# Tasks of every engine in a new order: VectorE and GpSimd on one SBUF

## The chip, the cores and the metric

The kernel runs on one core of a Trainium2 chip. The core has five engines with a program each: TensorE (PE in the profile; its weight loads are PEld), VectorE (DVE), ScalarE (ACT), GpSimd (POOL) and SyncE (SP, which issues the DMAs). They meet only through semaphores. The metric is the device time of one execution in microseconds (us), the median of several runs.

## The reference

Sixteen graphs (batches) of 512 nodes with 256 features pass through four residual layers; `adj` is a dense 512x512 matrix for each graph. Ahead of each layer stands a layer norm with a relu.

```python
h = relu(layernorm(x)); x = x + L0(h)   # hypergraph convolution, 256 -> 512 -> 256
h = relu(layernorm(x)); x = x + L1(h)   # attention with 8 heads, plus adj terms
h = relu(layernorm(x)); x = x + L2(h)   # pairwise weights exp(leaky(8*tanh((s_i+s_j)/8)))
h = relu(layernorm(x)); x = x + L3(h)   # relu([h, adj @ h / deg] @ W.T)

# L0: H = (adj != 0); each conv is D^-1 H B^-1 H^T (x W^T) + b,
#     relu and layer norm between the two convs, y + x at the end
# L1: (softmax(q k^T / 8)*0.33 + 0.33*adj + 0.33*exp(-adj)) @ v, then @ W_out + b_out
# L2: A = exp(...) * adj, each row scaled to adj's row sum; A @ x @ w
```

## The kernel before, in words

**Stages and rounds.** The work on one batch is cut into three stages. F is the first two layer norms and L0, up to the first q and k of the attention; A is the attention; B is the rest of L1 (the adj terms and the output projection, gz and wo), L2, L3 and the store. `parts()` yields 18 rounds: in round r stand stage F of batch r, A of batch r - 1 and B of batch r - 2, as far as they exist. So in the fourteen middle rounds three batches are in flight, and the first two and the last two rounds have fewer.

**Tasks.** A task is a small function of one engine: "score 5" is six matmuls of TensorE, "bias 5" one instruction of VectorE. `STREAMS` groups the tasks in lists with a letter each, and in a list the order is fixed. F is the long chain of stage F, B that of stage B, and the attention's tasks have letters of their own (Q qk, V v, Z zv, S score, M max, I bias, E exp, H high, L low, T turn, P pv, N heads, O orow); X, G, J and K are loads, the mask, the turned adj and gz. `ORDER` holds a string of letters for each engine and kind of round (lines 108 to 139). Each letter means: the next task of that list. `tasks_of()` turns a string into tasks, and `walk()` calls the engine's function for each one. The three kinds of round have the same strings, and what doesn't exist in a round is left out. So each engine works in the order of its string, and where a task isn't ready the engine waits, with all that stands behind it.

**PSUM.** All of TensorE's products but the scores and pv go through four banks that rotate in TensorE's own order (`use_of`, `claim`): a product waits until the product four places before it, in that order, has been evicted. A new order on TensorE thus also changes whose eviction a product waits for. The scores have three banks of their own (psS), and pv has one (psO).

**The attention's chain.** A score block of 128 rows and one pair of heads goes through eight steps: score (TensorE, L1245), max (VectorE, L955, adds the mask and takes the row maximum), bias (VectorE, L962, two columns), exp (ScalarE, L702, twice), high (ScalarE, L715, the f16 part), low (VectorE, L969, what the f16 part leaves, 128x1024 from two tensors in SBUF), turn (a transposing DMA) and pv (TensorE, L1263). Sixteen such blocks make a batch.

**The chain of stage F that the prediction steps through.** GpSimd turns the moments of a layer norm into a scale in four small steps (L508, L511 a power, L514, L517). ScalarE applies it in eight activations (h0, L615), GpSimd adds three times 128x1024 elements behind them (L530, which the m products need; L531 and L533, which they don't), TensorE makes four m products (L1150 and L1151 in turn), ScalarE and VectorE evict them (L621; L897, L900, L891). Then come u (evicted at L941), four w1 products (L1125; evicted by VectorE at L907, L861 takes their statistics), the moments (L870), the scale, four activations of ScalarE (ln1_apply, L640), and the transposes gt (TensorE, L1174).

**Other names.** qk: products at L1125, evicted by ScalarE (L675) and then VectorE (L928). zv: evicted by ScalarE at L689. dn: sixteen tiny products, read by VectorE at L878 to L887. In stage B: y, evicted at L1017; sb, the pairwise sums, whose tanh is ScalarE's L747; leaky (VectorE, L1022); pair_exp (ScalarE, L766, and GpSimd, L557); o2 (TensorE, L1310); result (VectorE, L1042). Where two evictions are named, the second one releases the bank.

Of the kernel before, what the change touches and what calls it, by code (L numbers as in the profile page):

```python
# [106 lines left out]

ORDER = {
    "FA": {
        "sp": ("JJJJXTXTTTTTTTTTTTTTTTOOBOO"),  # L110
        "pool": ("KKKKGFFBBBBBFBFOOFOO"),
        "act": ("VVEVEQHVEJQEHJJQJEEHEEHEFFZFGFEHZFQEEQHEQFEFFFHZBZEBBEFHFEBEBBHBEFBEFHBBBBEFEFHEEHFE"
                "FFFFEHEEHFEFFBFEBHFBFEEFFHBBBBFOFFOOFFO"),
        "dve": ("VMMIVMMVQIMVLQMMMILQIMMKKFKILBFFKMLMIMBMFBLBBIBBBBQMMQLFQFFFFFFMFILNMMIMBBFFLBMBBMIF"
                "IBLFFMBMBBBLFFFFMFIFLNMBBBIBBBMLMBBIMBMLIFLMFMFFNIBFFBLFFLFFFFFFFFFNFBBFBBBBBBFF"),
        "pe": ("VVSVSQVSJQJSJQKSJKKBFFZSKFPFBZFSPBQBQSPQPFFFFSZZSFBBFPSBBBFBBFSPFPFSPBBBBPSPFFFFSPFF"
                "FSFBPFBFFPFBFFBFFPBBPPBFFBBBFF"),
    },
    "FAB": {
        "sp": ("JJJJXTXTTTTTTTTTTTTTTTOOBOO"),  # L120
        "pool": ("KKKKGFFBBBBBFBFOOFOO"),
        "act": ("VVEVEQHVEJQEHJJQJEEHEEHEFFZFGFEHZFQEEQHEQFEFFFHZBZEBBEFHFEBEBBHBEFBEFHBBBBEFEFHEEHFE"
                "FFFFEHEEHFEFFBFEBHFBFEEFFHBBBBFOFFOOFFO"),
        "dve": ("VMMIVMMVQIMVLQMMMILQIMMKKFKILBFFKMLMIMBMFBLBBIBBBBQMMQLFQFFFFFFMFILNMMIMBBFFLBMBBMIF"
                "IBLFFMBMBBBLFFFFMFIFLNMBBBIBBBMLMBBIMBMLIFLMFMFFNIBFFBLFFLFFFFFFFFFNFBBFBBBBBBFF"),
        "pe": ("VVSVSQVSJQJSJQKSJKKBFFZSKFPFBZFSPBQBQSPQPFFFFSZZSFBBFPSBBBFBBFSPFPFSPBBBBPSPFFFFSPFF"
                "FSFBPFBFFPFBFFBFFPBBPPBFFBBBFF"),
    },
    "AB": {
        "sp": ("JJJJXTXTTTTTTTTTTTTTTTOOBOO"),  # L130
        "pool": ("KKKKGFFBBBBBFBFOOFOO"),
        "act": ("VVEVEQHVEJQEHJJQJEEHEEHEFFZFGFEHZFQEEQHEQFEFFFHZBZEBBEFHFEBEBBHBEFBEFHBBBBEFEFHEEHFE"
                "FFFFEHEEHFEFFBFEBHFBFEEFFHBBBBFOFFOOFFO"),
        "dve": ("VMMIVMMVQIMVLQMMMILQIMMKKFKILBFFKMLMIMBMFBLBBIBBBBQMMQLFQFFFFFFMFILNMMIMBBFFLBMBBMIF"
                "IBLFFMBMBBBLFFFFMFIFLNMBBBIBBBMLMBBIMBMLIFLMFMFFNIBFFBLFFLFFFFFFFFFNFBBFBBBBBBFF"),
        "pe": ("VVSVSQVSJQJSJQKSJKKBFFZSKFPFBZFSPBQBQSPQPFFFFSZZSFBBFPSBBBFBBFSPFPFSPBBBBPSPFFFFSPFF"
                "FSFBPFBFFPFBFFBFFPBBPPBFFBBBFF"),
    },
}

# [1225 lines left out]
```

## Time and profile before

| | before |
|---|---|
| median of 3 runs | 2064.35 us (2061.89 to 2066.87) |
| the profiled execution | 2069.71 us, its span 2068.0 us |
| mean granted clock of TensorE | 0.967 |
| TensorE busy | 91% of the span |
| VectorE busy | 79% |
| ScalarE busy | 75% |
| GpSimd busy | 29% |

The span is what the trace covers; the execution's own time has 1.7 us around it. "Busy" is the time in which an engine had an instruction under way. The granted clock is a share of full speed, 2.4 GHz at 1.00. The first two rounds end at about 240 us of the span, the fourteen full ones at 1879 us, and the drain takes the rest. A full round is shown by what happens between 1059.5 and 1176.6 us: "first place" in the text is the stretch from h0 to the m products (1088 to 1107 us), "second place" the one from leaky to gt (1120 to 1144 us). In a timeline an instruction's row has its start, its length and what it is; "x6" means that six of a kind in a row are one row, whose length reaches from the first's start to the last's end. A bracket has the engine's idle time before it, and what ended it.

### The profile page before, as it was taken

Reading aid. Unit: us, or ns where it says so; the run is one execution under the profiler, and the core shown is the slowest. Engines: PE = TensorE matmul, PEld = TensorE weight load, DVE = VectorE, ACT = ScalarE, POOL = GpSimd, SP = SyncE. Lnnn points to the kernel's source line nnn. Section 1 sums busy time; section 2 is a strip of 40 time slices with the busy share of each in tenths; the row PEclk is TensorE's granted clock in tenths of the full one; section 3 lists DMA queues with packets and bytes.
Section 4 is the critical chain, followed back from the end, with each engine's and each line's share of the span. In section 5 each row is a group of like instructions: output and inputs, shape, how many; then the busy total and the mean of one; then the engine's idle time right before and its main releaser. Section 6 shows DMA issues by size and latency. Waiting matters only on the chain.

```text
span 2068.0 us, 46614 instructions
## 1 busy us (share of the span) xinstructions
PE 1876.4 (91%) x16542; PEld 1277.9 (62%) x16542; DVE 1628.1 (79%) x3852; ACT 1553.4 (75%) x3049; POOL 596.1 (29%) x605
## 2 busy tenths in 40 slices
PE   3378899999999999999999999999999999999766
PEld 2144567676666667666666667676666667666554
DVE  2548697989879797988979797988979797987822
ACT  1448687887978787887878787887878788796822
POOL 0102232324233233323324233323323233422221
PEclk9688999999999999999999999999999999999877
DMA  4016655656564555656564555665464555655520
GB/s 121 1 41 111 123 96 94 130 88 140 91 137 83 121 103 87 139 93 134 93 134 86 120 95 92 140 97 133 88 135 85 111 111 88 140 94 108 102 66 11
DMA packets 671988, 210.07 MB, mean 102 GB/s; under 512 B 634640, under 2 KB 654736, under 8 KB 671760
## 3 DMA queue, kind: packets, MB, share of 16 engines
q1 hardware_dynamic: 671760, 207.09, 52.5%
q8 instruction: 135, 2.21, 0.4%
q14 instruction: 93, 0.76, 0.1%
HBM read 47.62 MB, written 8.39 MB: 27 GB/s over the span
## 4 chain that ended last, share of the span: by engine, by line
PE 51%; DVE 25%; issue 11%; ACT 8%; POOL 3%; SPq 1%; DMA 1%; DVEq 0%; ACTq 0%; POOLq 0%
PE bank L1125 15%; PE bank L1181 6%; PE bank L1325 5%; DVE pieces L969 5%; DVE rows L955 5%; PE psS L1245 4%; PE psO L1263 4%; PE bank L1159 3%; PE bank L1199 3%; DVE stats L861 3%; PE bank L1209 2%; DVE nbias L962 2%; ACT rbuf L640 2%; PE bank L1174 2%; DVE deg L1007 1%
## 5 line engine op out<-in xcount | busy, mean ns | idle before, releaser
L702 ACT ACTIVATE rows<-rows,nbias,escale 128x512 f32<-128x512 f32 x512 | 412.9, 807 | 43.0 <-DVE nbias L962 43.0
L955 DVE CUSTOM_DVE_ANT_0 rows<-psS,mbias 128x512 f32<-128x512 f32 x512 | 341.3, 684 | 24.5 <-PE psS L1245 22.1
L969 DVE TENSOR_TENSOR pieces<-rows,pieces 128x1024 f16<-128x1024 f32 x256 | 340.1, 1328 | 11.2 <-ACT pieces L715 9.5
L715 ACT ACTIVATE pieces<-rows 128x1024 f16<-128x1024 f32 x256 | 270.0, 1055 | 3.8
L1263 PEld LDWEIGHTS psO<-vs,pt 128*128 128x128 f16 x6144 | 205.6, 98 | 65.9 <-issue 46.9
L1263 PE MATMUL psO<-vs,pt 128*128 128x64 f16 x6144 | 221.8, 194 | 5.9 <-DVE orow L982 5.3
L1245 PE MATMUL psS<-qk 64*128 64x512 f16 x1536 | 211.6, 381 | 3.9 <-DVE smax L955 2.8
L557 POOL TENSOR_TENSOR th<-th,adjb 128x512 f32<-128x512 f32 x64 | 98.7, 1573 | 325.0 <-ACT th L766 325.0
L1125 PE MATMUL bank<-cols,wqks 128*128 128x512 f16 x768 | 188.4, 386 | 3.0 <-DVE cols L941 3.0
L508 POOL TENSOR_TENSOR vpe<-moments,eps_tile 128x4 f32<-128x4 f32 x80 | 43.3, 541 | 507.8 <-DVE moments L870 507.8
L540 POOL TENSOR_TENSOR th<-th,adjb 128x512 f32<-128x512 f32 x64 | 94.9, 1493 | 178.2 <-ACT th L732 177.6
L1310 PE MATMUL bank<-yz,th 128*128 128x257 f32 x512 | 123.6, 395 | 12.6 <-POOL th L557 12.6
L1272 PE MATMUL bank<-zs,th 128*128 128x256 f32 x512 | 124.1, 391 | 0.5 <-POOL th L540 0.5
L1125 PEld LDWEIGHTS bank<-cols,wqks 128*128 128x128 f16 x768 | 73.2, 99 | 81.8 <-issue 12.9
L928 DVE SCALAR_TENSOR_TENSOR qk<-bank,wback,qk 128x512 f16<-128x512 f32 x128 | 95.1, 743 | 35.9 <-ACT qk L675 35.8
L675 ACT ACTIVATE qk<-bank,wback 128x512 f16<-128x512 f32 x128 | 87.4, 683 | 45.4 <-PE bank L1125 45.3
L1181 PE MATMUL bank<-w2t,rbuf 128*128 128x256 f32 x512 | 118.8, 385 | 1.1 <-ACT rbuf L646 1.0
L1245 PEld LDWEIGHTS psS<-qk 64*128 64x128 f16 x1536 | 54.4, 94 | 103.1 <-issue 57.2
L1325 PE MATMUL bank<-yz,adjb 128*128 128x256 f32 x512 | 117.0, 381 | 0.9 <-ACT hb L784 0.9
L1310 PEld LDWEIGHTS bank<-yz,th 128*128 128x128 f32 x512 | 97.6, 195 | 32.8 <-POOL th L557 18.9
L545 POOL TENSOR_TENSOR opiece<-orow,opiece 128x512 f16<-128x512 f32 x64 | 76.6, 1197 | 126.2 <-ACT opiece L724 126.2
L1272 PEld LDWEIGHTS bank<-zs,th 128*128 128x128 f32 x512 | 96.3, 193 | 23.9 <-issue 6.4
(182 smaller groups left out, 4140.6 us busy)
## 6 DMA issues: line engine op xcount, KB each, us to landing
rbuf<-in_adj_dram SPq DMA_DIRECT2D x16, 1024.0 KB, 6.3
adjb<-in_adj_dram SPq DMA_DIRECT2D x64, 256.0 KB, 3.7
xs<-in_x_dram SPq DMA_DIRECT2D x16, 512.0 KB, 4.4
pt<-pieces SPq DMA_TRANSPOSE x512, 3.2
...
```

The source lines that it names most:

```text
L557: pool.tensor_tensor(th[:, t, :], th[:, t, :], adjb[:, t, :], ALU.mult).then_inc(pair_done, 1)
L702: act.activation(rows[:, slot, e, :], rows[:, slot, e, :], ACT.Exp, bias=nbias[:, slot, e:e + 1], scale=escale[:, b.slot, t:t + 1], accum_ ...
L715: act.activation(pieces[:, n % PIECE_SLOTS, 0], rows[:, n % ROW_SLOTS], ACT.Copy).then_inc(high_done, 1)
L955: dve.tensor_tensor_reduce(rows[:, slot, e, :], psS[b.nth(2 * PAIR_TILES, g) % 3][:], mbias[:, b.slot], 1.0, -3.4e38, ALU.add, ALU.max, sm ...
L969: dve.tensor_tensor(pieces[:, n % PIECE_SLOTS, 1], rows[:, n % ROW_SLOTS], pieces[:, n % PIECE_SLOTS, 0], ALU.subtract).then_inc(low_done, 1)
L1125: last = pe.matmul(out_, stationary(i, f), moving(j, f), start=(n == 0), stop=(n == len(steps) - 1))
L1181: last = pe.matmul(out_[:, 0:D], rbuf[:, t, h * P:(h + 1) * P], w2t[:, h, :], start=(h == 0), stop=(h == HD - 1))
L1245: last = pe.matmul(psS[(first + e) % 3][:], qk16[half, 0, i, p, t * P:(t + 1) * P], qk16[half, 1, j, p, :], start=(n == 0), stop=(n == len ...
L1263: last = pe.matmul(to, pt[:, n % TURNED_SLOTS, i, e, j, :], vs[:, j, 2 * p + e, c, :], start=(m == 0), stop=(m == len(steps) - 1))
L1272: last = pe.matmul(out_[:, 0:D], th[:, t, j * P:(j + 1) * P], zs[:, j, :], start=(j == 0), stop=(j == NT - 1))
L1310: last = pe.matmul(out_[:, 0:D + 1], th[:, t, j * P:(j + 1) * P], yz[:, j, 0:D + 1], start=(j == 0), stop=(j == NT - 1))
L1325: last = pe.matmul(out_[:, 0:D], adjb[:, t, j * P:(j + 1) * P], yz[:, j, 0:D], start=(j == 0), stop=(j == NT - 1))
```

## The change

Only the strings in `ORDER` change, and in each list the order stays as it was: tasks of different lists change places on SyncE, GpSimd, ScalarE, VectorE and TensorE. No task is added, removed or altered. The two short strings, for the full round:

```diff
     "FAB": {
-        "sp": ("JJJJXTXTTTTTTTTTTTTTTTOOBOO"),
-        "pool": ("KKKKGFFBBBBBFBFOOFOO"),
+        "sp": ("JJJJXXTTTTTTTTTTTTTTTTOOBOO"),
+        "pool": ("KKKGKFFBBBBBFBFOOFOO"),
...
```

The strings of ScalarE (123 letters), VectorE (164) and TensorE (114) are new throughout. What stands in a row now is shown at the two places.

**First place, ScalarE, from the last of the eight h0 activations (L615) on.** Before:

```order
L615 ACTIVATE hz<-xs,nmr,rstd 128x256
L675 ACTIVATE qk16<-bank1,wback 128x512 [waits score_ready,qk_ready]
L702 ACTIVATE rows,esum<-rows,nbias,escale 128x512 [waits einv_done,nbias_done] x2
L675 ACTIVATE qk16<-bank3,wback 128x512 [waits score_ready,qk_ready]
L715 ACTIVATE pieces<-rows 128x1024 [waits turned2,exp_done]
L702 ACTIVATE rows,esum<-rows,nbias,escale 128x512 [waits einv_done,nbias_done]
L675 ACTIVATE qk16<-bank0,wback 128x512 [waits score_ready,qk_ready]
L621 ACTIVATE mm<-bank1,binv 128x256 [waits binv_done]
L702 ACTIVATE rows,esum<-rows,nbias,escale 128x512 [waits einv_done,nbias_done]
```

and now:

```order
L615 ACTIVATE hz<-xs,nmr,rstd 128x256
L675 ACTIVATE qk16<-bank3,wback 128x512 [waits score_ready,qk_ready]
L702 ACTIVATE rows,esum<-rows,nbias,escale 128x512 [waits einv_done,nbias_done]
L675 ACTIVATE qk16<-bank0,wback 128x512 [waits score_ready,qk_ready]
L702 ACTIVATE rows,esum<-rows,nbias,escale 128x512 [waits einv_done,nbias_done]
L675 ACTIVATE qk16<-bank1,wback 128x512 [waits score_ready,qk_ready]
L715 ACTIVATE pieces<-rows 128x1024 [waits turned2,exp_done]
L689 ACTIVATE zs<-bank2,zscale 128x256 [waits gz_ready,mask_done,zv_ready]
L702 ACTIVATE rows,esum<-rows,nbias,escale 128x512 [waits einv_done,nbias_done] x2
```

The three qk evictions (L675) stand closer together, with one exp between two of them; two exps come later than before, and the eviction of a zv tile (L689) now follows, with two exps behind it.

**First place, VectorE, what it does while GpSimd has its three additions.** Before:

```order
L962 TENSOR_SCALAR nbias<-smax,escale 128x2 [waits max_dve]
L990 SCALAR_TENSOR_TENSOR xb<-bank0,wmix,xs 128x256 [waits gz_dve,wo_ready]
L861 BN_STATS stats<-xb 128x6 [waits wo_dve] x2
L870 BN_AGGR moments<-stats 128x2 [waits lnb2_stats] x4
L928 SCALAR_TENSOR_TENSOR qk16<-bank3,wback,qk16 128x512 [waits qk_act]
L955 ISA rows,smax<-psS1,mbias 128x512 [waits score_ready,low_done]
L955 ISA smax 128x1
L955 ISA rows,smax<-psS2,mbias 128x512 [waits score_ready]
L955 ISA smax 128x1
L928 SCALAR_TENSOR_TENSOR qk16<-bank1,wback,qk16 128x512 [waits qk_act]
L969 TENSOR_TENSOR pieces<-rows,pieces 128x1024 [waits high_done]
L897 TENSOR_SCALAR binv<-bank3 128x1 [waits m_ready]
```

and now:

```order
L870 BN_AGGR moments<-stats 128x2 [waits lnb2_stats] x4
L928 SCALAR_TENSOR_TENSOR qk16<-bank1,wback,qk16 128x512 [waits qk_act]
L955 ISA rows,smax<-psS0,mbias 128x512 [waits score_ready]
L955 ISA smax 128x1
L928 SCALAR_TENSOR_TENSOR qk16<-bank2,wback,qk16 128x512 [waits qk_act]
L928 SCALAR_TENSOR_TENSOR qk16<-bank3,wback,qk16 128x512 [waits qk_act]
L955 ISA rows,smax<-psS1,mbias 128x512 [waits score_ready,low_done]
L955 ISA smax 128x1
L962 TENSOR_SCALAR nbias<-smax,escale 128x2 [waits max_dve]
L969 TENSOR_TENSOR pieces<-rows,pieces 128x1024 [waits high_done]
L878 TENSOR_REDUCE bank2<-bank2 128x4 [waits dn_ready]
```

The bias (L962) stood ahead of the last wo eviction (L990); now one comes behind three qk evictions (L928) and two maxima. The last of the three qk evictions stood behind a low (L969) and the first m product's L897; now it stands ahead of the bias and of the low, and dn (L878) follows.

**Second place, VectorE, from leaky (L1022) to the next maxima.** Before:

```order
L1022 SCALAR_TENSOR_TENSOR th<-th 128x512 [waits sb_act] x3
L969 TENSOR_TENSOR pieces<-rows,pieces 128x1024 [waits high_done]
L907 SCALAR_TENSOR_TENSOR rbuf<-bank0,dinv1,b1row 128x512 [waits dn_dve,w1_ready]
L861 BN_STATS stats<-rbuf 128x6 [waits relu_done]
L907 SCALAR_TENSOR_TENSOR rbuf<-bank1,dinv1,b1row 128x512 [waits dn_dve,w1_ready]
L861 BN_STATS stats<-rbuf 128x6 [waits relu_done]
L955 ISA rows,smax<-psS2,mbias 128x512 [waits score_ready,low_done]
L955 ISA smax 128x1
L861 BN_STATS stats<-rbuf 128x6 [waits relu_done]
L962 TENSOR_SCALAR nbias<-smax,escale 128x2 [waits max_dve]
```

and now:

```order
L962 TENSOR_SCALAR nbias<-smax,escale 128x2 [waits max_dve] x2
L1022 SCALAR_TENSOR_TENSOR th<-th 128x512 [waits sb_act] x4
L907 SCALAR_TENSOR_TENSOR rbuf<-bank3,dinv1,b1row 128x512 [waits dn_dve,w1_ready]
L861 BN_STATS stats<-rbuf 128x6 [waits relu_done]
L969 TENSOR_TENSOR pieces<-rows,pieces 128x1024 [waits high_done]
L907 SCALAR_TENSOR_TENSOR rbuf<-bank0,dinv1,b1row 128x512 [waits dn_dve,w1_ready]
L861 BN_STATS stats<-rbuf 128x6 [waits relu_done]
L907 SCALAR_TENSOR_TENSOR rbuf<-bank1,dinv1,b1row 128x512 [waits dn_dve,w1_ready]
L861 BN_STATS stats<-rbuf 128x6 [waits relu_done] x2
L870 BN_AGGR moments<-stats 128x2 [waits ln1_stats] x4
L955 ISA rows,smax<-psS0,mbias 128x512 [waits score_ready,low_done]
L955 ISA smax 128x1
```

All four leaky steps are in a row, a low (L969) stands behind the next w1 tile and not ahead of it, and the moments (L870) follow the last statistics at once, where a maximum and a bias stood among them.

**Second place, TensorE, from a w1 tile to the transposes gt (L1174).** Before:

```order
L1125 MATMUL bank<-w1s,cols 128x512 x6
L1245 MATMUL psS<-qk 128x512 x6
L1263 MATMUL psO<-vs,pt 128x64 x24
L1310 MATMUL bank<-yz,th 128x257 x16
L1263 MATMUL psO<-vs,pt 128x64 x24
L1245 MATMUL psS<-qk 128x512 x6
L1263 MATMUL psO<-vs,pt 128x64 x24
L1174 MATMUL bank<-ident,rbuf 128x128 x16
```

and now:

```order
L1125 MATMUL bank<-w1s,cols 128x512 x6
L1263 MATMUL psO<-vs,pt 128x64 x24
L1245 MATMUL psS<-qk 128x512 x6
L1125 MATMUL bank<-w1s,cols 128x512 x12
L1263 MATMUL psO<-vs,pt 128x64 x24
L1310 MATMUL bank<-yz,th 128x257 x16
L1263 MATMUL psO<-vs,pt 128x64 x24
L1245 MATMUL psS<-qk 128x512 x6
L1174 MATMUL bank<-ident,rbuf 128x128 x12
```

One score and one pv have left the stretch between the last w1 tile and gt.

## Rows read from the trace of the kernel before

**Rows 1.** The page: busy time, share and instructions of each engine.
```profile
PE 1876.4 (91%) x16542; PEld 1277.9 (62%) x16542; DVE 1628.1 (79%) x3852; ACT 1553.4 (75%) x3049; POOL 596.1 (29%) x605
```

**Rows 2.** Stretches: busy of PE, PEld, DVE, ACT, POOL; clock, DMA share, GB/s.
```profile
240.10:1879.00 1638.90, 1595.91 (x14422) 1090.51 (x14421) 1406.62 (x3333) 1340.43 (x2647) 524.64 (x519) 1.00 0.58 109
```

**Rows 3.** Waits of PE, 240 to 1879: us in total, times, longest.
```profile
PE bank L1150 <- DVE qk L928: 24.4, 14, 1.8
PE bank L1174 <- ACT rbuf L640: 14.4, 14, 1.0
PE bank L1310 <- POOL th L557: 2.9, 14, 0.2
```

**Rows 4.** Timeline of PE, first place: start, us, instruction.
```profile
1101.87 0.27 PE L1150 MATMUL bank<-hz,hmat 128*128 128x258 f16 x1
1101.98 0.27 PE L1151 MATMUL bank<-hz,hmat 128*128 128x256 f16 x1
```

**Rows 5.** Groups of DVE, 240 to 1879: busy us, mean ns, idle before.
```profile
L969 DVE TENSOR_TENSOR pieces<-rows,pieces 128x1024 f16<-128x1024 f32 x224 | 298.5, 1333 | 7.5 <-ACT pieces L715 5.8
L962 DVE TENSOR_SCALAR nbias<-smax,escale 128x2 f32<-128x2 f32 x224 | 87.1, 389 | 1.0
L1042 DVE SCALAR_TENSOR_TENSOR hb<-hb,xb 128x256 f32<-128x256 f32 x56 | 56.3, 1024 | 0.0
```

**Rows 6.** Timeline of DVE, first place.
```profile
1095.12 2.04 DVE L962 TENSOR_SCALAR nbias<-smax,escale 128x2 f32<-128x2 f32 x1
...
1099.69 0.69 DVE L955 CUSTOM_DVE_ANT_0 rows<-psS,mbias 128x512 f32<-128x512 f32 x1
...
1100.31 0.74 DVE L928 SCALAR_TENSOR_TENSOR qk<-bank,wback,qk 128x512 f16<-128x512 f32 x1
1100.97 2.00 DVE L969 TENSOR_TENSOR pieces<-rows,pieces 128x1024 f16<-128x1024 f32 x1
...
1107.07 0.22 DVE L962 TENSOR_SCALAR nbias<-smax,escale 128x2 f32<-128x2 f32 x1
```

**Rows 7.** Timeline of DVE, second place.
```profile
1125.53 2.30 DVE L969 TENSOR_TENSOR pieces<-rows,pieces 128x1024 f16<-128x1024 f32 x1
...
1129.01 0.73 DVE L907 SCALAR_TENSOR_TENSOR rbuf<-bank,dinv,b1row 128x512 f32<-128x512 f32 x1
...
1143.19 1.23 DVE L969 TENSOR_TENSOR pieces<-rows,pieces 128x1024 f16<-128x1024 f32 x1
```

**Rows 8.** Timeline of POOL, first place: in brackets idle before, and releaser.
```profile
1095.07 2.07 POOL L530 TENSOR_TENSOR hz<-hrow,hz 128x1024 f16<-128x1024 f32 x1 [4.15 <-ACT hz L615]
...
1099.53 2.35 POOL L533 TENSOR_TENSOR xs<-xs,b2row 128x1024 f32<-128x1024 f32 x1
```

**Rows 9.** Timeline of POOL, ahead of and behind both places.
```profile
1088.22 2.14 POOL L511 TENSOR_TENSOR rstd<-vpe,half_power 128x4 f32<-128x4 f32 x1
...
1132.04 1.09 POOL L508 TENSOR_TENSOR vpe<-moments,eps_tile 128x4 f32<-128x4 f32 x1 [0.59 <-DVE moments L870]
...
1142.85 1.01 POOL L511 TENSOR_TENSOR rstd<-vpe,half_power 128x4 f32<-128x4 f32 x1
```

**Rows 10.** Timeline of ACT, first place.
```profile
1090.95 0.60 ACT L615 ACTIVATE hrow<-xs,nmr,rstd 128x256 f32<-128x256 f32 x1 [0.52 <-POOL nmr L517]
...
1094.90 0.66 ACT L675 ACTIVATE qk<-bank,wback 128x512 f16<-128x512 f32 x1
1095.47 0.80 ACT L702 ACTIVATE rows<-rows,nbias,escale 128x512 f32<-128x512 f32 x1
```

**Rows 11.** Timeline of PE, second place.
```profile
1123.95 1.46 PE L1125 MATMUL bank<-w1s,cols 128*128 128x512 f16 x6
...
1135.14 0.82 PE L1245 MATMUL psS<-qk 64*128 64x512 f16 x6
1135.89 0.87 PE L1263 MATMUL psO<-vs,pt 128*128 128x64 f16 x24
```

**Rows 12.** Timeline of ACT, second place.
```profile
1134.81 2.93 ACT L640 ACTIVATE rbuf<-rbuf,nmr,rstd 128x512 f32<-128x512 f32 x4 [0.30 <-POOL nmr L517]
```

More of the change, by code:

```diff
@@ L109 @@
     "FA": {
-        "sp": ("JJJJXTXTTTTTTTTTTTTTTTOOBOO"),
-        "pool": ("KKKKGFFBBBBBFBFOOFOO"),
[L112 to L117, printed above, removed]
+        "sp": ("JJJJXXTTTTTTTTTTTTTTTTOOBOO"),
@@ new lines @@
+        "pool": ("KKKGKFFBBBBBFBFOOFOO"),
+        "act": ("VVVEQEHVEQEJHQEJJEHEJGEFEEFHFHFFQEQEQHZEEZFFHFFZBZEEFBBHEEFBBHBBEBEFHBBBEBFFEFEEHHFF"
+                "FFFEEHEEFHFBFEEFHBBFFFEFEBHBBBFOOFFFOFO"),
+        "dve": ("VMMVIMMVIQMMLIVQMMLQIKMMLIKFBKBFFMMKIBLBBBBBLMBQMQQMILFFFMFIFFFMFFLNMMMIFBBLMFBBMIBB"
+                "LMMFIIBBBBFFLFFFFFFMMNBLBBBBBIMBLBBMMIMILFFLNFMFMBBFIFLFFLFFFFFFFFFBNBBFBFBBBBFF"),
+        "pe": ("VVSVSQSVQSJQJJSKJBKKBFSFFFKPBPBQSQQZSPZFFFSFFZPSZFBPBFSBBBBBSFPFPSFFPBBBBPSFFFPFSPFF"
+                "FFPSBBPFFFFBBFFFBFBPPBPBFFBBFF"),
@@ L118 @@
     },
     "FAB": {
[L120 to L127, printed above, removed]
+        "sp": ("JJJJXXTTTTTTTTTTTTTTTTOOBOO"),
@@ new lines @@
+        "pool": ("KKKGKFFBBBBBFBFOOFOO"),
+        "act": ("VVVEQEHVEQEJHQEJJEHEJGEFEEFHFHFFQEQEQHZEEZFFHFFZBZEEFBBHEEFBBHBBEBEFHBBBEBFFEFEEHHFF"
+                "FFFEEHEEFHFBFEEFHBBFFFEFEBHBBBFOOFFFOFO"),
+        "dve": ("VMMVIMMVIQMMLIVQMMLQIKMMLIKFBKBFFMMKIBLBBBBBLMBQMQQMILFFFMFIFFFMFFLNMMMIFBBLMFBBMIBB"
+                "LMMFIIBBBBFFLFFFFFFMMNBLBBBBBIMBLBBMMIMILFFLNFMFMBBFIFLFFLFFFFFFFFFBNBBFBFBBBBFF"),
+        "pe": ("VVSVSQSVQSJQJJSKJBKKBFSFFFKPBPBQSQQZSPZFFFSFFZPSZFBPBFSBBBBBSFPFPSFFPBBBBPSFFFPFSPFF"
+                "FFPSBBPFFFFBBFFFBFBPPBPBFFBBFF"),
@@ L128 @@
     },
     "AB": {
[L130 to L137, printed above, removed]
+        "sp": ("JJJJXXTTTTTTTTTTTTTTTTOOBOO"),
@@ new lines @@
+        "pool": ("KKKGKFFBBBBBFBFOOFOO"),
+        "act": ("VVVEQEHVEQEJHQEJJEHEJGEFEEFHFHFFQEQEQHZEEZFFHFFZBZEEFBBHEEFBBHBBEBEFHBBBEBFFEFEEHHFF"
+                "FFFEEHEEFHFBFEEFHBBFFFEFEBHBBBFOOFFFOFO"),
+        "dve": ("VMMVIMMVIQMMLIVQMMLQIKMMLIKFBKBFFMMKIBLBBBBBLMBQMQQMILFFFMFIFFFMFFLNMMMIFBBLMFBBMIBB"
+                "LMMFIIBBBBFFLFFFFFFMMNBLBBBBBIMBLBBMMIMILFFLNFMFMBBFIFLFFLFFFFFFFFFBNBBFBFBBBBFF"),
+        "pe": ("VVSVSQSVQSJQJJSKJBKKBFSFFFKPBPBQSQQZSPZFFFSFFZPSZFBPBFSBBBBBSFPFPSFFPBBBBPSFFFPFSPFF"
+                "FFPSBBPFFFFBBFFFBFBPPBPBFFBBFF"),
```

## The prediction

> **What bounds the kernel now.** I read four views, in this order. The page [rows 1] shows TensorE busy for 91% of the span, VectorE for 79%, ScalarE for 75%, GpSimd for 29%. The table of stretches, over the fourteen rounds in which three batches are in flight [rows 2], shows how much there is to win: 1638.9 us, TensorE busy in 1595.9 of them, its granted clock at 1.00 throughout. One round lasts 1638.9 / 14 = 117.1 us. The list of waits for the same stretch [rows 3] says what the idle rest is: three waits, each met once in every round. TensorE waits 1.8 us for VectorE's release of a PSUM bank (24.4 us in all), 1.0 us for ScalarE's normalised rows (14.4 us) and 0.2 us for GpSimd's product (2.9 us). That is 41.7 us, and nothing else of size. The records of two m products are 0.27 us long and begin 0.11 us apart [rows 4]: idle time is counted from a record's end, so each of these 42 waits is worth up to 0.16 us more: 41.7 + 6.7 = 48.4 us is all that a new order can take out of these rounds. So TensorE bounds them, and the sum is made of its three waits, not of VectorE's busy time.
>
> This matters because VectorE's own loss is twice as large. Three of its groups [rows 5] have means far above what one instruction takes alone: the subtraction at L969 1333 ns where a free one takes 1.23 us, the scaling at L962 389 ns where a free one takes 0.22 us [rows 6, 7], the addition at L1042 1024 ns. The reason is visible where they meet GpSimd. GpSimd's first big subtraction runs from 1095.07 to 1097.14 [rows 8]; the scaling that VectorE began at 1095.12 took 2.04 us instead of 0.22, and ended with it [rows 6]. The subtraction begun at 1100.97 took 2.00 us instead of 1.23, as GpSimd's third one ran until 1101.88 [rows 6, 8]. Whoever begins first makes the other wait: GpSimd's power, begun together with a VectorE subtraction at 1088.22, took 2.14 us instead of 1.01, and its small addition at 1132.04 took 1.09 us behind VectorE's L969 [rows 9].
>
> **The change, part by part.** No instruction is added or removed; all costs are waits.
>
> *Place 1, behind GpSimd's three additions of the layer norm (L530, L531, L533).* Before, the scaling falls on the first of them and the subtraction on the third; together they push VectorE's eviction of the last qk bank to 1103 or later, and TensorE's fourth m product, which takes that bank, waits 1.8 us [rows 3]. In the new order the qk evictions stand ahead of both, and the fourth m product takes the bank that the dn step leaves. That wait goes. What is late next? I place the new order on the clock of the eight ScalarE activations at L615, whose first begins at 0. GpSimd's first subtraction begins at 1095.07 - 1090.95 = 4.12, its third instruction at 8.58, and that ends at 10.93 [rows 8, 10]. Behind the eight, ScalarE now has qk, exp, qk, exp, qk: 3.95 + 0.57 + 0.80 + 0.57 + 0.80 + 0.66 = 7.35 [rows 10]. VectorE takes up the last eviction 0.03 later, passes on after 0.66, does the maximum at L955 in 0.62 [rows 6] and comes to the scaling at 8.66. GpSimd's third instruction began at 8.58. So I expect the scaling to be held until 10.93, as it is now held by the first one, a wait of 2.3 us, and with 0.08 us to spare. Behind it on ScalarE stand two exps and then the eviction of zv's second tile, which the table has moved behind them; with the time of one L615 activation for it (3.95 / 8) it ends at 10.97 + 0.80 + 0.80 + 0.49 = 13.06. TensorE's third m product takes that bank. Counting TensorE's own work, it comes there 0.95 us sooner than it came to the fourth (one score, 0.75, added ahead of it, one pv, 0.8 [rows 11], and one m product, 8 x 0.11 = 0.9, taken away). The fourth it could have begun at 1101.98 + 0.11 = 1102.09 [rows 4], which is 11.1 on this clock. The L615 activations come about 1.2 us sooner too, because VectorE's subtraction no longer falls on GpSimd's power (2.14 against 1.01 [rows 9]). That makes 11.1 - 0.95 + 1.2 = 11.4 on this clock, and a wait of 13.06 - 11.4 = 1.7 us, 1.6 to 1.8 with what the steps were rounded by. I take the whole 1.8: **place 1 gains nothing**; the wait changes its owner. The other bound, with the scaling free, is the full wait: 1.8 + 0.16 us per round, 27 us in fourteen.
>
> *Place 2, from the leaky step to the transposes at L1174.* Now the subtraction at 1125.53 meets GpSimd's four products (L557) and takes 2.30 us [rows 7], a product waits for it in turn, and TensorE's second o2 product waits 0.2. VectorE starts on the last w1 tile at 1129.01, 3.6 us after TensorE ended it (1123.95 + 1.46) [rows 7, 11]. The layer norm's scale on GpSimd starts behind another L969 (1.09), and ScalarE ends its four activations at 1137.74 [rows 9, 12], TensorE having run dry at 1135.89 + 0.87 = 1136.76 [rows 11]. In the new order TensorE does sb ahead of the first w1 tile, 1.3 us (six matmuls of 512 columns as a w1 tile's, 1.46 less 0.16 [rows 11]), and tanh and the leaky steps follow as much sooner; two L962 and the maxima stand ahead of the four leaky steps, one w1 tile and its statistics stand between them and L969, and the moments come ahead of two maxima and of the next L969. Against that, TensorE has less to do between the last w1 tile and the transposes: one score (0.75) and one pv (0.87) of 1136.76 - 1125.41 - 0.22 = 11.1 us are moved away, which leaves 9.5. From the end of the last w1 tile I count: VectorE takes it up 1.3 us later instead of 3.6, 2.4 us to the end of the moments (1132.04 - 1129.01 = 3.0 now [rows 7, 9], less the maximum that stands between, 0.62), 2.1 us for GpSimd's scale, half of it the power's 1.01 [rows 9], and ScalarE is held 0.3 us longer by two exps and two copies ahead of its four activations, 2.93 us. That is 9.0 against 9.5: both waits go. **Gain: (14.4 + 2.9) + 28 x 0.16 = 21.8 us.**
>
> *Elsewhere.* The release of u's second tile on VectorE comes behind two exps on ScalarE, while y's fourth tile moves ahead of it on TensorE: a new wait of about 0.2 us per round, 2.8 us (bounds 0 and 11 us, the latter if the two exps, 2 x 0.80, count half). VectorE's addition at L1042 mostly leaves GpSimd's way; it is worth nothing, because nothing on TensorE waits for it: in the list of waits it releases nobody. If this cover went, the first qk product, behind the columns that VectorE splits after it, would be late next. SyncE only issues the load of x ahead of the first turned block, a third of a round early; no queue stands behind it. The fill (the first two rounds) and the drain keep the order inside each stage, and only the interleaving changes: I set 0, with 8 us either way, half a wait of each kind.
>
> Sum: 0 - 21.8 + 2.8 = -19.0 us. Against the profiled execution's 2069.7 us this is 2050.7; the median of the runs shown is 5.4 us lower, so I forecast **2045 us**. 0.2% of it, about 4 us, is what a measurement of this kernel can tell from no change.
>
> The trace shows that L962, which reads one tensor and a scalar of each partition, is held by GpSimd as the others are: 2.04 us [rows 6, 8]. The Trainium skill, page "SBUF — State Buffer", section "Who interferes with whom", has both cases: an instruction of VectorE with two SBUF inputs contends with GpSimd's reads, and so can a tensor_scalar in a mode that uses both ports; and issue order, not the operation, decides who is blocked. By its first clause alone place 1 would come out as in the first rival, 2018 us; by the second as I forecast. The trace agrees with the second.
>
> **The rivals.**
>
> *The scaling slips in ahead of GpSimd's third instruction.* My margin is 0.08 us. If VectorE's subtraction before it delays GpSimd's first instruction by a tenth of a microsecond, the order turns round, the eviction of zv's second tile comes at 11.0 to 11.3 and no wait is left: 2045 - 14 x (1.8 + 0.16) = 2018 us. For it: that subtraction ends, by my count, within 0.1 us of GpSimd's start. Against: the row at 1095.12 shows that 0.05 us of lead is enough for GpSimd [rows 6, 8].
>
> *Slower: TensorE reaches the transposes sooner than the moments do.* The cover is cut by 1.6 us, and the chain under it is measured: 1137.74 - 1125.41 = 12.3 us [rows 11, 12]. If it does not shorten, the wait is 12.3 - 9.5 = 2.8 us instead of 1.0, +25 us in fourteen rounds, +3 for y: about 2092 us. It decides from the point where the chain stays above 9.5 + 1.2 = 10.7 us. For it: ScalarE stands full here, with two exps and two copies moved in front of the four activations. Against: 2.3 us of the chain is VectorE's lag, which comes from the held L969 and from an order that changes.
>
> *The waits only move.* Each engine's table is new, and a few of the releases have less than 0.3 us to spare; sum near zero, 2064 us. For it: ScalarE's tasks behind the first scores run without a pause. Against: VectorE is idle for 117.1 - 1406.6 / 14 = 16.6 us of a round [rows 2], so small delays are made good.
>
> *A full gain on VectorE's side.* Whoever credits VectorE's lost time (224 x 0.17 + 224 x 0.11 + 56 x 0.6 = 96 us, the means of [rows 5] less what one takes alone) gets 1968 us. TensorE's waits exclude it: 48.4 us is the most.
>
> **How the numbers follow.** Forecast 0.46; slipping in 0.25; waits only move 0.14; slower 0.15. The range runs from 2012 us (slipping in, less the drain's bound) to 2072 us (waits move, plus the bound); it leaves out the slower case and a tail. Faster by over 0.2%: 0.46 + 0.25 and a little less for overlap, 0.70; within 0.2%: 0.12; slower: 0.18.
>
> **What would show it.** In the list of waits of the changed kernel: TensorE's waits for L640 and L557 gone, one of 1.6 to 1.8 us before the m product remaining, now released by ScalarE's L689; L962 held for over 2 us once per round by L533; a round of 115.7 us. A round of about 114 us and no hold of L962 there is the first rival; a wait at L1174 above 2 us the slower one.

## The result, and the profile after

The changed kernel takes 2038.85 us (median of 4 runs, 2037.0 to 2041.55), the one before 2065.61 us beside it (4 runs): a ratio of 0.9872, 95% interval 0.9852 to 0.9893, about 27 us less. The forecast was 2045 us, with 2012 to 2072 as its range.

The page's line of busy time, against [rows 1]:

```profile
PE 1861.4 (91%) x16542; PEld 1283.4 (63%) x16542; DVE 1583.7 (78%) x3852; ACT 1548.3 (76%) x3049; POOL 545.7 (27%) x605
```

The table of stretches for fourteen full rounds (columns as in [rows 2]):

```profile
264.00:1873.00 1609.00, 1581.26 (x14421) 1095.87 (x14420) 1364.61 (x3333) 1336.08 (x2647) 477.48 (x518) 1.00 0.58 111
```

Fourteen rounds take 1609.0 us instead of 1638.9. VectorE is busy 42 us less in them, GpSimd 47 us less, and what the time fell by is 30 us. The list of TensorE's waits in the rounds from 240 to 1855 us, against [rows 3], is down to one entry of size:

```profile
PE bank L1150 <- ACT zs L689: 25.6, 14, 2.0
PE psS L1245 <- DVE smax L955: 0.3, 2, 0.2
```

The three groups of VectorE of [rows 5]:

```profile
L969 DVE TENSOR_TENSOR pieces<-rows,pieces 128x1024 f16<-128x1024 f32 x224 | 277.0, 1237 | 53.8 <-ACT pieces L715 53.8
L962 DVE TENSOR_SCALAR nbias<-smax,escale 128x2 f32<-128x2 f32 x224 | 77.5, 352 | 0.5
...
L1042 DVE SCALAR_TENSOR_TENSOR hb<-hb,xb 128x256 f32<-128x256 f32 x56 | 37.0, 680 | 0.0
```

So the lows (L969) do come at times at which GpSimd leaves them nearly free, 1237 instead of 1333 ns, and the results (L1042) come closer to that: 680 instead of 1024, where the shortest one took 408. The bias (L962) is still held, and the timelines of one round show where. First GpSimd, VectorE, ScalarE and TensorE at the first place:

```profile
971.94 2.36 POOL L533 TENSOR_TENSOR xs<-xs,b2row 128x1024 f32<-128x1024 f32 x1
```

```profile
972.02 2.30 DVE L962 TENSOR_SCALAR nbias<-smax,escale 128x2 f32<-128x2 f32 x1
974.24 1.21 DVE L969 TENSOR_TENSOR pieces<-rows,pieces 128x1024 f16<-128x1024 f32 x1
```

```profile
974.36 0.81 ACT L702 ACTIVATE rows<-rows,nbias,escale 128x512 f32<-128x512 f32 x1 [2.34 <-DVE nbias L962]
...
975.97 0.45 ACT L689 ACTIVATE zs<-bank,zscale 128x256 f32<-128x256 f32 x1
```

```profile
976.57 0.27 PE L1150 MATMUL bank<-hz,hmat 128*128 128x258 f16 x1 [1.82 <-ACT zs L689]
```

GpSimd's third addition begins 0.08 us ahead of the bias, the bias ends with it, the two exps follow, then the eviction of zv's second tile, then the third m product. Second place, from the last w1 tile to gt, on TensorE, VectorE, GpSimd and ScalarE:

```profile
997.12 2.76 PE L1125 MATMUL bank<-w1s,cols 128*128 128x512 f16 x12
...
1009.01 1.53 PE L1174 MATMUL bank<-ident,rbuf 128*128 128x128 f32 x12
```

```profile
1000.91 0.73 DVE L907 SCALAR_TENSOR_TENSOR rbuf<-bank,dinv,b1row 128x512 f32<-128x512 f32 x1
```

```profile
1003.50 0.20 POOL L508 TENSOR_TENSOR vpe<-moments,eps_tile 128x4 f32<-128x4 f32 x1 [0.16 <-DVE moments L870]
```

```profile
1005.76 2.91 ACT L640 ACTIVATE rbuf<-rbuf,nmr,rstd 128x512 f32<-128x512 f32 x4
```

The last w1 tile ends at 999.88, VectorE takes it up 1.0 us later (3.6 before), and ScalarE has the normalised rows at 1008.67, 0.34 us before gt begins. gt waits for nothing.

**A round in pieces.** From the starts of all of TensorE's products in ten steady rounds, a round is 2.26 us shorter (117.1 to 114.8). 1.20 of it is the wait at gt, 0.49 the shorter o2 products with the wait ahead of them, 0.07 the first place; y takes 0.09 more. The other 0.6 us are short delays that the list of waits does not have, because a matmul's record reaches past the next one's possible start; 0.39 of them are at z. Of before and of after (TensorE's timeline, z products and what follows):

```profile
1147.46 1.99 PE L1181 MATMUL bank<-w2t,rbuf 128*128 128x256 f32 x8
1149.46 0.66 PE L1209 MATMUL bank<-ident,hb 128*128 128x128 f32 x4
```

```profile
1013.10 7.15 PE L1181 MATMUL bank<-w2t,rbuf 128*128 128x256 f32 x32
1020.09 0.86 PE L1263 MATMUL psO<-vs,pt 128*128 128x64 f16 x24
```

Before, eight matmuls of z hold TensorE for 2.00 us up to the next product; after, four times eight take 6.99, which is 1.75 for eight. The difference of 0.25 us is in no idle time, since the record alone is 1.99. By the starts of the eight, 0.16 of it lie ahead of L1209 (the last z matmul starts 0.38 ahead of it, where two z matmuls are 0.22 apart) and 0.10 at the first of the eight (0.32 ahead of the second), which follows another product.

### The profile page after: what moved, and what is told of

Same layout as the page of the kernel before. It is cut to its first block, busy times and chain, and to the rows that moved or that the text cites. A ratio compares the mean times of both kernels' runs of the same rounds, so it can differ in the third digit from the quotient of the medians.

```text
span 2039.8 us, 46614 instructions
## 1 busy us (share of the span) xinstructions
PE 1861.4 (91%) x16542; PEld 1283.4 (63%) x16542; DVE 1583.7 (78%) x3852; ACT 1548.3 (76%) x3049; POOL 545.7 (27%) x605
## 4 chain that ended last, share of the span: by engine, by line
PE 69%; DVE 9%; ACT 6%; issue 5%; POOL 2%; DMA 0%; SPq 0%; ACTq 0%; DVEq 0%; POOLq 0%
PE bank L1125 20%; PE psS L1245 7%; PE psO L1263 6%; PE bank L1310 6%; PE bank L1325 5%; PE bank L1181 5%; PE bank L1272 5%; PE bank L1199 2%; PE bank L1159 2%; PE bank L1281 2%; PE bank L1209 2%; DVE nbias L962 2%; ACT rows L702 2%; DVE deg L1007 2%; PE bank L1289 2%
## 5 line engine op out<-in xcount | busy, mean ns | idle before, releaser
L969 DVE TENSOR_TENSOR pieces<-rows,pieces 128x1024 f16<-128x1024 f32 x256 | 316.2, 1235 | 62.6 <-ACT pieces L715 62.3
L1263 PEld LDWEIGHTS psO<-vs,pt 128*128 128x128 f16 x6144 | 210.5, 98 | 48.9 <-issue 19.5
L508 POOL TENSOR_TENSOR vpe<-moments,eps_tile 128x4 f32<-128x4 f32 x80 | 30.9, 386 | 611.5 <-DVE moments L870 611.5
L557 POOL TENSOR_TENSOR th<-th,adjb 128x512 f32<-128x512 f32 x64 | 95.3, 1522 | 321.6 <-ACT th L766 321.6
L675 ACT ACTIVATE qk<-bank,wback 128x512 f16<-128x512 f32 x128 | 87.1, 680 | 79.2 <-PE bank L1125 77.9
L540 POOL TENSOR_TENSOR th<-th,adjb 128x512 f32<-128x512 f32 x64 | 80.7, 1273 | 205.1 <-ACT th L732 205.1
L928 DVE SCALAR_TENSOR_TENSOR qk<-bank,wback,qk 128x512 f16<-128x512 f32 x128 | 95.2, 743 | 33.0 <-ACT qk L675 33.0
L1181 PE MATMUL bank<-w2t,rbuf 128*128 128x256 f32 x512 | 114.5, 382 | 0.9 <-ACT rbuf L646 0.9
```

The lines of the kernel that those rows point to most:

```text
L557: pool.tensor_tensor(th[:, t, :], th[:, t, :], adjb[:, t, :], ALU.mult).then_inc(pair_done, 1)
L969: dve.tensor_tensor(pieces[:, n % PIECE_SLOTS, 1], rows[:, n % ROW_SLOTS], pieces[:, n % PIECE_SLOTS, 0], ALU.subtract).then_inc(low_done, 1)
L1181: last = pe.matmul(out_[:, 0:D], rbuf[:, t, h * P:(h + 1) * P], w2t[:, h, :], start=(h == 0), stop=(h == HD - 1))
L1263: last = pe.matmul(to, pt[:, n % TURNED_SLOTS, i, e, j, :], vs[:, j, 2 * p + e, c, :], start=(m == 0), stop=(m == len(steps) - 1))
```

## The experiments

Two questions were open. What at the first place makes TensorE wait, now that the time there is as long as before? And is it the order at the second place that gave the gain, or VectorE's relief as such? All edits are to the changed kernel, but for before_third_late; the diffs show tasks in the order of the engine's string. All ratios are to the kernel before.

### The hold taken past what waits for it

**zv_first.**

```diff
 ScalarE: high 5, zv 0,
-         exp 12, exp 13, zv 1,
+         zv 1, exp 12, exp 13,
          m 0, m 1
```

> Edit: of the changed kernel, ScalarE's eviction of zv's second tile is put ahead of the two exps that wait for the held bias. GpSimd and VectorE keep their order, the hold stays. Theory: the bank is free at once, TensorE's third m product doesn't wait; next late is dn, which VectorE reaches at 975.4 behind the held bias and a low and ends at 976.5, where the fourth m product would come at 975.6: a wait of 0.9 us takes the place of 1.8, and the gain is 14 x 0.95 = 13 us, about 2026 us (2021 to 2031). Rival (the chain behind the third m product is not what TensorE waits for): 2039 us.

**zv_first_dn**, the same and on VectorE:

```diff
 VectorE: max 14, bias 6,
-         low 5, dn,
+         dn, low 5,
          m 0, m 1
```

> Edit: as the last one, and on VectorE dn stands ahead of the low behind the held bias. Theory: dn ends at 975.4, before the fourth m product comes, and both waits are gone although VectorE is held for 2.3 us as before: 14 x 1.9 = 27 us, about 2012 us (2008 to 2018). Rival (time that VectorE is held is lost): 2039 us, or 2026 if only the first bank counted.

**bias_early.**

```diff
 VectorE: max 13, qk 3 0,
+         bias 6,
          qk 3 1, max 14,
-         bias 6,
          low 5, dn
```

> Edit: of the changed kernel, VectorE's bias is moved three instructions up, behind the second of the three qk evictions (it needs only the maximum that stands there already). It then comes to GpSimd's second addition (969.5 to 971.87) and not to the third. Theory (a hold lasts until the instruction of GpSimd that began first has ended): the bias ends at about 971.9 instead of 974.3, the exps and the zv eviction come 2.3 us sooner; the last qk eviction comes some 0.5 us later and with it the first m product, the low behind it meets the third addition, and dn ends where it ended, so that 0.9 us of wait is left: 14 x 0.95 = 13 us, about 2026 us (2019 to 2033). If the bias is not held by the second addition at all, about 2012 us; if it is held until all three additions are through, 2039 us or above.

Measured: 0.9881 (0.9866 to 0.9896, 2038.69 us), 0.9875 (0.9860 to 0.9889, 2037.41 us) and 0.9864 (0.9849 to 0.9878, 2034.38 us). None can be told from the changed kernel's 0.9872. They were expected at 2026, 2012 and 2026 us, and all three missed their ranges. The eviction of zv's second tile is no longer waited for in any of them, and the same time is waited elsewhere. TensorE's waits in zv_first and in zv_first_dn:

```profile
PE bank L1150 <- DVE dinv L887: 12.5, 14, 1.1
PE bank L1125 <- DVE mm L891: 7.9, 14, 0.6
PE psS L1245 <- DVE smax L955: 3.5, 14, 0.3
```

```profile
PE bank L1125 <- DVE mm L891: 22.5, 14, 1.7
PE psS L1245 <- DVE smax L955: 3.5, 14, 0.3
```

Behind dn, which I had named, stand the m evictions of VectorE (L891), which I had not. bias_early shows the hold itself as I expected it, with the time unchanged (GpSimd's second addition, then VectorE):

```profile
966.55 2.36 POOL L531 TENSOR_TENSOR xs<-xs,hrow 128x1024 f32<-128x1024 f32 x1
968.99 2.36 POOL L533 TENSOR_TENSOR xs<-xs,b2row 128x1024 f32<-128x1024 f32 x1
```

```profile
967.39 1.55 DVE L962 TENSOR_SCALAR nbias<-smax,escale 128x2 f32<-128x2 f32 x1
968.85 0.74 DVE L928 SCALAR_TENSOR_TENSOR qk<-bank,wback,qk 128x512 f16<-128x512 f32 x1
...
970.12 2.31 DVE L969 TENSOR_TENSOR pieces<-rows,pieces 128x1024 f16<-128x1024 f32 x1
```

The bias, begun at 967.39, ends at 968.94, with the second addition (968.91). Then the low is held by the third one and takes 2.31 us where a free one takes 1.21. VectorE loses 1.3 and 1.1 us there, against 2.1 in the changed kernel, and the time is the same.

My theory of one chain through zv fell here. In its place: everything that VectorE and ScalarE do behind the hold, up to the last m eviction that u needs, comes later by the hold. The chain through zv is only one of two that are nearly equally long. VectorE's first m eviction (L891) and TensorE's zv product that takes its bank, first in the changed kernel, then in zv_first:

```profile
977.62 0.48 DVE L891 SCALAR_TENSOR_TENSOR mm<-bank,binv,mm 128x256 f16<-128x256 f32 x1
```

```profile
978.35 0.82 PE L1125 MATMUL bank<-wvo,cols 128*128 128x256 f16 x6
```

```profile
974.31 0.48 DVE L891 SCALAR_TENSOR_TENSOR mm<-bank,binv,mm 128x256 f16<-128x256 f32 x1
```

```profile
974.94 0.82 PE L1125 MATMUL bank<-wvo,cols 128*128 128x256 f16 x6 [0.56 <-DVE mm L891]
```

In zv_first the first m eviction (L891) ends at 974.79, and the zv product that takes its bank begins at 974.94; in the changed kernel that product began 0.25 us behind the eviction (978.35 and 978.10). So TensorE had 0.1 us to win there, and the next wait, for a maximum, grew from 0.16 to 0.25 us and took that.

### The hold taken away, or its place filled

**third_late.** This run is lost as a test. The new task stood in stage F's list directly behind h0, and a letter F in GpSimd's string means the next task of that list. So the addition came at ln1's place, and ln1's scale behind lnb3's, much later.

```diff
-    ... [("h0",), ("dn",)]
+    ... [("h0",), ("h0_bias",), ("dn",)]
-        "pool": ("KKKGKFFBBBBBFBFOOFOO"),
+        "pool": ("KKKGKFFBBBBBFBFFOOFOO"),
```

> Edit: of the changed kernel, GpSimd's third addition (L533) is taken out of h0 and done after the scale of the layer norm of stage B's last part (lnb3), some 40 us later in the round. Theory (the bias of VectorE is held by this addition, behind it two exps and the zv eviction on ScalarE, and behind that TensorE's third m product): the 2.3 us hold goes, the wait of 1.8 us with it, 14 x 1.9 = 27 us, so about 2012 us (2008 to 2018). VectorE may be held as long elsewhere in the round, at no cost. Rival 1 (the bias is late because of VectorE's own queue, GpSimd has no part in it): 2039 us. Rival 2 (what VectorE loses to GpSimd anywhere is lost time): the hold moves to another place, 2039 us too, but with a wait of TensorE at that place.

Measured 1.0643 (1.0623 to 1.0663), 2194.28 us. The list of waits names what was done instead (L1177 and L643 are gt and ln1_apply, three lines down):

```profile
PE bank L1177 <- ACT rbuf L643: 144.4, 13, 11.4
```

It shows only that the scale of ln1 is on TensorE's path: 11.4 us of waiting in each round.

**third_late2**, with the task at the place that was meant:

```diff
-    ... [("ln1",), ("ln1_apply",)]
+    ... [("ln1",), ("h0_bias",), ("ln1_apply",)]
-        "pool": ("KKKGKFFBBBBBFBFOOFOO"),
+        "pool": ("KKKGKFFBBBBBFBFFOOFOO"),
```

> Edit: the third addition (L533) out of h0 as in third_late, but now its task stands in stage F's list behind the scale of ln1, so that in GpSimd's string it comes behind lnb3 and no other task of GpSimd is late. Theory, after the runs that only moved evictions (zv_first, zv_first_dn): what bounds the first place is not one eviction but all of VectorE's and ScalarE's work behind the hold: u's first product starts 9.4 us after the held bias in the changed kernel and in zv_first. Without the hold all of it comes 2.1 to 2.3 us sooner, the wait of 1.8 us goes and none takes its place: 14 x 1.9 = 27 us, about 2012 us (2008 to 2020). Rival 1 (something else holds u's start, such as TensorE's work itself): 2036 us. Rival 2 (a hold costs its length wherever it lies): the addition now meets a low of VectorE some 40 us later and takes the gain back, 2036 us.

Measured 0.9732 (0.9715 to 0.9748), 2006.03 us: 1.4% below the changed kernel's ratio, 29 us, and 6 us below the expected 2012. In the steady rounds no wait of an engine is left in TensorE's list. And the hold is still there, at another place: GpSimd's moved addition (now L536) and a bias (now L965) about 40 us later.

```profile
994.97 2.36 POOL L536 TENSOR_TENSOR xs<-xs,b2row 128x1024 f32<-128x1024 f32 x1
```

```profile
995.19 2.18 DVE L965 TENSOR_SCALAR nbias<-smax,escale 128x2 f32<-128x2 f32 x1
```

This is the clearest result of the study. VectorE is held just as long by the same instruction; at the first place that cost 2 us of every round, here nothing. In this run GpSimd's next steps at the first place come sooner too, so it alone does not tell VectorE's release from GpSimd's; the next run does.

**dn_under** leaves GpSimd alone and puts VectorE's and ScalarE's work for dn and the m products ahead of the bias.

```diff
 VectorE: max 14,
-         bias 6, low 5, dn, m 0, m 1, max 15, m_low 0, bias 7
+         dn, m 0, m 1, bias 6, m_low 0, low 5, max 15, bias 7
 ScalarE: zv 0,
-         exp 12, exp 13, zv 1, m 0, m 1
+         zv 1, m 0, m 1, exp 12, exp 13
```

> Edit: GpSimd as in the changed kernel. VectorE does dn and the first two m steps ahead of the bias that is held, and the first m_low between that bias and the low; ScalarE evicts zv's second tile and the first two m products ahead of the two exps that wait for the bias. So under GpSimd's third addition VectorE does work that reads PSUM or a few columns, and comes to the bias when the addition is over. Theory: the bias ends at 974.5 as before, but dn and the m steps, 2 us of work, are done by then and not behind it: u's first product can start 1.9 us sooner, about 2012 us (2008 to 2020). Rival 1 (the small steps of dn and m are held by the addition as the bias is): 2036 to 2039 us. Rival 2 (the exps, 0.2 us later, and the pieces behind them bound it): 2025 to 2036 us.

Measured 0.9787 (0.9771 to 0.9803), 2017.28 us, 17.5 us below the changed kernel's ratio and some 11 us above third_late2: most of the gain, not all. The bias is not held (0.21 us), and the work put under the third addition, which ran from 958.98 to 961.34, isn't either (GpSimd, then VectorE):

```profile
958.98 2.36 POOL L533 TENSOR_TENSOR xs<-xs,b2row 128x1024 f32<-128x1024 f32 x1
```

```profile
959.69 0.18 DVE L882 RECIPROCAL dinv<-bank 128x4 f32<-128x4 f32 x1
...
960.51 0.16 DVE L900 RECIPROCAL binv<-binv 128x1 f32<-128x1 f32 x1
...
961.36 0.21 DVE L962 TENSOR_SCALAR nbias<-smax,escale 128x2 f32<-128x2 f32 x1
```

What is left is one wait, for a maximum that stands behind the low and two more m steps:

```profile
PE psS L1245 <- DVE smax L955: 9.7, 14, 0.7
```

One measure orders all six kernels: how long u's first product starts after GpSimd's second addition, which begins ahead of the hold. The two rows (GpSimd, then TensorE) in the changed kernel, then in third_late2:

```profile
969.50 2.36 POOL L531 TENSOR_TENSOR xs<-xs,hrow 128x1024 f32<-128x1024 f32 x1
```

```profile
981.44 1.89 PE L1159 MATMUL bank<-htm,mm 128*128 128x512 f16 x8
```

```profile
951.25 2.37 POOL L531 TENSOR_TENSOR xs<-xs,hrow 128x1024 f32<-128x1024 f32 x1
```

```profile
961.12 1.89 PE L1162 MATMUL bank<-htm,mm 128*128 128x512 f16 x8
```

| kernel | from second addition to u, us | steady round, us | ratio |
|---|---|---|---|
| changed | 11.94 | 114.8 | 0.9872 |
| zv_first | 11.93 | 114.8 | 0.9881 |
| zv_first_dn | 11.92 | 114.8 | 0.9875 |
| bias_early | 11.86 | 114.7 | 0.9864 |
| dn_under | 10.61 | 113.5 | 0.9787 |
| third_late2 | 9.87 | 112.7 | 0.9732 |

The rest of the round is 102.8 to 102.9 us in all of them. 11.94 - 9.87 = 2.07 us in fourteen rounds are 29 us, which is what third_late2 gained. VectorE's busy time does not order them: in fourteen steady rounds it is 1338 us in dn_under and 1360 in third_late2, the faster of the two (some 1364 in the changed kernel).

### Which place gave the gain

**first_old** and **second_old** cut the strings between the two places (there both orders have done the same tasks) and join one half of before with one half of the change:

```diff
 first_old:
+  the strings of before up to u's eviction
   the strings of the change behind it
 second_old:
   the strings of the change up to u's eviction
+  the strings of before behind it
```

> Edit: the strings of before up to u's eviction in the middle of the round (the first 55 tasks of TensorE, 75 of VectorE, 56 of ScalarE, 8 of GpSimd, which are the same tasks in both orders), those of the change behind it. So only the second place is changed. Theory (the gain is the two waits of the second place and some short stalls of TensorE beside it): 14 x (1.20 + 0.49) = 24 us, with the stalls behind it at z up to 30, so about 2040 us (2034 to 2044), and the wait of the fourth m product for VectorE's qk is back at 1.8 us. Rival (VectorE's relief as such counts: 42 us of busy time less in fourteen rounds, more than half of it in the first place): half the gain at most, 2052 us.

> Edit: the other half: the strings of the change up to u's eviction, those of before behind it. Only the first place is changed. Theory: the waits at L1174 (1.0 us) and L1310 (0.2 us) are back, the one at the third m product is as in the change, and the time is that of before: 2062 us (2056 to 2067). Rival (VectorE's relief counts): 2052 us or below.

Measured: first_old 0.9930 (0.9915 to 0.9945, 2049.07 us), second_old 1.0016 (1.0006 to 1.0025, 2065.62 us). The new strings up to u's eviction alone, with the first place (second_old), gain nothing, and the time is 0.16% longer than before. A steady round is 0.3 us shorter (116.8 instead of 117.1 us), but the first two rounds take 200.5 us instead of 195.5. Behind the wait of the first place, those at gt and o2 are back:

```profile
PE bank L1150 <- ACT zs L689: 25.6, 14, 2.0
PE bank L1174 <- ACT rbuf L640: 13.3, 13, 1.0
PE bank L1310 <- POOL th L557: 2.9, 14, 0.2
```

The new strings behind u's eviction alone, with the second place (first_old), gain 0.7%, some 14 us, where 24 us were expected. The waits of first_old:

```profile
PE bank L1150 <- DVE qk L928: 24.0, 14, 1.8
PE bank L1125 <- DVE cols L941: 10.4, 14, 0.8
```

Here the waits at gt and o2 are gone, the one of the first place is that of before, and at the seam there is a new one of 0.8 us (y behind u's eviction at L941), which neither whole order has. 10.4 + 14 x 0.16 = 12.6 us are lost to it, and without it this half might have brought about 27 us, which no run shows. I had not reckoned with a seam; so the sign of the split is shown, its size only to within this wait. 2049 us by itself lies outside the range of my theory and near the rival's 2052. What speaks against VectorE's relief as such is second_old: VectorE is busy 18 us less than before in fourteen steady rounds there (24 in first_old), and the time is not shorter. The relief was also not mostly in the first half, as the rival had it.

**moments_late.**

```diff
 VectorE: ln1_stats 2, ln1_stats 3,
-         ln1 (moments), max 24, max 25,
+         max 24, max 25, ln1 (moments),
          heads 1
```

> Edit: of the changed kernel, VectorE does the moments of the layer norm in stage F behind the two maxima that follow them, 1.2 us later, as it stood before. Theory (the chain from the last w1 tile to the transposes at L1174 decides, with 0.3 us to spare in the changed kernel, and ScalarE is held 0.4 us by two copies anyway): ScalarE's four activations come 0.8 us later, TensorE waits 0.5 to 0.7 us there, 14 x 0.6 = 8 us, about 2047 us (2043 to 2051). Rival (the second place is cured by something else, the chain has room): 2039 us.

Measured 1.0001 (0.9991 to 1.0010), 2061.68 us: the whole gain is gone, three times what I expected. The wait for L640 is back with 1.3 us (18.6 us in all), and the rows say why it is more than 0.6. VectorE's next low, which now follows the moments by 1.5 us instead of 2.9, falls on GpSimd's last step of the scale (VectorE, GpSimd, ScalarE):

```profile
1017.46 1.22 DVE L969 TENSOR_TENSOR pieces<-rows,pieces 128x1024 f16<-128x1024 f32 x1
```

```profile
1017.66 1.07 POOL L517 TENSOR_TENSOR nmr<-vpe,minus_one 128x4 f32<-128x4 f32 x1
```

```profile
1018.77 2.93 ACT L640 ACTIVATE rbuf<-rbuf,nmr,rstd 128x512 f32<-128x512 f32 x4 [1.56 <-POOL nmr L517]
```

A step of 0.20 us takes 1.07, because the low began 0.2 us ahead of it. So, counted from the last w1 tile, 1.2 us of delay at VectorE's moments became 2.0 at GpSimd's last step. At ScalarE's four activations it is 1.7, since two copies held ScalarE for 0.4 us anyway, and 1.7 less the 0.34 to spare is the wait. A steady round is 1.4 us longer, 20 us in fourteen, and the two rounds of the fill take 4.3 us more.

### The remaining runs

**before_third_late**, an edit to the kernel before: the addition alone, moved as in third_late2.

```diff
-        "pool": ("KKKKGFFBBBBBFBFOOFOO"),
+        "pool": ("KKKKGFFBBBBBFBFFOOFOO"),
```

> Edit: the kernel before, with nothing changed but GpSimd's third addition, moved behind lnb3's scale as in third_late2. Theory (in the order before, the fourth m product waits for the last qk eviction, which stands behind a low that the third addition held for 0.8 us; the first addition still holds the bias, and the waits of the second place are not touched): the wait of 1.8 us falls to 1.0, 14 x 0.8 = 11 us, about 2052 us (2045 to 2058). Rival (the addition alone was the trouble, and the new order of the other engines adds little): 2035 us or below.

Measured 0.9943 (0.9928 to 0.9958), 2051.71 us, as expected; the wait for L928 is at 1.0 us, those at gt and o2 are where they were. In the old order the same move is worth 12 us, in the new one 29: there the first addition still holds a bias for 2.02 us and a wait of 1.0 us stays.

**fill_old** uses the strings of before in the fill, and **best** is third_late2 with that.

```diff
-    "FA": the new strings
+    "FA": the strings of before
```

> Edit: the changed kernel with the strings of before in the two rounds that have no stage B (the fill); these have entries of their own in the table. Between the first and the fourth adjacency (L855) the changed kernel takes 318.0 us where the kernel before takes 312.2, although its steady round is 2.3 us shorter. Theory (the new strings are worse where stage B is missing): 5 us less, about 2034 us (2030 to 2037). Rival (the difference is that of two executions): 2039 us.

> Edit: third_late2, with the strings of before in the two rounds of the fill as in fill_old. Theory (the two gains lie in different stretches and add up, 33 us and 3 us against the changed kernel): about 2003 us (2000 to 2006). Rival (fill_old's 3 us was the scatter of executions): 2006 us.

Measured 0.9870 (0.9856 to 0.9885, 2035.87 us) and 0.9714 (0.9698 to 0.9730, 2005.42 us). In the profiles the first two rounds take 197.8 us in fill_old instead of 201.7, but neither ratio can be told from its partner's (0.9872 and 0.9732). Both third_late2 and best beat the changed kernel clearly, by 1.4 and 1.6%, and the one before by 2.7 and 2.9%.

## Why the prediction was right, and where it was not

*The bound.* That TensorE bounds the rounds and that its waits make the sum, not VectorE's busy time, held. VectorE lost 42 us of busy time and the time fell by 27, and third_late2 shows a hold of full length that costs nothing. But 48.4 us as "all that a new order can take out" was wrong. third_late2, which adds one more move to the new order, takes 117.1 - 112.7 = 4.4 us out of a round, 61 us in fourteen. The list of waits leaves out stalls that a matmul's record covers; the bound should have come from the distances between starts.

*Place 1.* Forecast: the wait changes its owner, to ScalarE's L689, 1.6 to 1.8 us, the bias held from 0.08 us behind the third addition's start. Measured: 1.8 us, L689, 0.08 us. The count on the clock of the L615 activations was right to a tenth: the bias came at 972.02 - 963.36 = 8.66 as counted, and the eviction ended at 13.06. The price on its other side was not: I took this wait for one chain, of which the eviction of zv's second tile was the end. zv_first, zv_first_dn and bias_early show that with the eviction early nothing is won. The first rival (the bias slips in ahead of the third addition, 2018 us) was met by no run. bias_early is the nearest: there the bias is through ahead of that addition, which then holds the low, and the time is 2034 us. So a bias that slips in would hardly have brought 2018; what brings the wait, and more, is to take the addition away (third_late2, 2006 us).

*Place 2.* Forecast -21.8 us; by the starts (1.20 + 0.49) x 14 = 23.7 us. The chain was counted as 9.0 us against 9.5 of cover; it measured 1008.67 - 999.88 = 8.8 against 1009.01 - 999.88 = 9.1. moments_late shows that it decides and how thin the cover is, and also the mechanism of the slower rival (the chain not shortened): with the moments late the kernel is back at the time of before. That rival's own price, 2092 us, was not met by any run.

*Elsewhere.* The new wait for y was put at 2.8 us and is about 1. The addition at L1042 was put at nothing; it is 0.34 us shorter in 56 instructions and no wait of TensorE names it, but no run tested it alone. Fill and drain were put at 0 with 8 us either way: of the profiled execution's 28.2 us (2069.71 to 2041.55) the fourteen rounds are 29.9, so the rest is 1.7 us slower. That this is near 0 is luck: between the first and the third adjacency (L855) the changed kernel takes 201.7 us instead of 195.5, the start ahead of them is 2.6 us shorter, and from the sixteenth on it takes 281.5 instead of 285.9.

*The sum.* -19.0 us were forecast and 28.2 came in the profiled execution. Most of the 9 us between lies in the short delays that I had not listed, 0.6 x 14 = 8 us. For the same reason the round is 114.8 us and not the 115.7 that I had named as a sign. The lower end of the range is a slip: 2018 less 8 is 2010, not 2012.
